# Sixteen turns instead of four in TensorE's loop body of the graph layers

## The chip, the cores and the metric

The kernel runs on one core of a Trainium2 chip. A core has five engines that run their own instruction streams and meet only through semaphores: TensorE (PE; PEld is the loading of its weights), VectorE (DVE), ScalarE (ACT), GpSimd (POOL) and SyncE (SP, which here only issues DMAs). The metric is the device time of one execution in microseconds. Before the change it was 8416.01 us, the median of three runs (8411.57 to 8440.42 us).

## The reference, cut to what matters

Four graph networks run one after another over 3125 nodes and 103125 directed edges, each followed by a layer norm of x plus its result. The change touches the first network alone, the one with four equal layers:

```python
h = h @ W_in + b_in
def layer(hc, p):                               # four times
    w1, b1, w2, b2, m1, c1, m2, c2 = p
    m = concatenate([hc[row], hc[col]], axis=1)
    m = silu(m @ w1 + b1)                       # one message per edge
    m = silu(m @ w2 + b2)
    agg = segment_sum(m, row, num_segments=N)
    z = concatenate([hc, agg], axis=1)
    z = silu(z @ m1 + c1) @ m2 + c2             # node update
    return hc + z
```

The second network (attention over the edges), the third (messages with edge features) and the fourth (a normalised sum) use other code. The third network runs through the same function as the layers, with other arguments.

## The kernel before, in words

**Tiles and turns.** The edges are sorted by node and padded to 832 tiles of 128 edges. One *turn* handles eight tiles, so a layer has 104 turns. In a turn the two node halves of a message are gathered and added up (`gather_p`: eight tiles through `ptab`, and four of them through `qs3` by two one-hot matmuls each), the second linear layer is applied, and the messages are summed by node into four PSUM banks through one-hot matmuls.

**Pipeline of a turn.** `edge_messages` (line 1237) writes one body per engine. Turn k of TensorE works on three eighths of the pipeline at once: it turns the sums of tile group k-4 around (line 1312, four transposes), gathers for group k-3 (lines 1484 to 1491), applies the second layer for group k-4 (lines 1338 and 1340), and sums group k-5 (line 1349, eight products). Before them it loads numbers into registers: which blocks the tiles of the group lie in (line 1452, once for the gathers and once for the sums) and the windows (line 1464). These registers address the operands of the matmuls. POOL fetches the rows of four tiles of a turn, three turns ahead (line 1286), DVE makes the one-hot matrices (lines 1397 to 1403) and the sums (lines 1413, 1419), ACT applies the two activations (lines 1366, 1378), SP fetches the keys (line 1258).

**Loops.** `turns` (line 128) lays the turns of one engine out. Some turns at the start and the end are written out one by one, with constants for all numbers (`Turn.fixed`). The others run in a hardware loop whose body holds `unroll` turns; there the turn's number is a register, and what depends on it is worked out from that register. The count of turns written out ahead of the loop is `lead` (8 here), rounded up to a multiple of `unroll`; the loop gets as many whole bodies as fit, the rest follows written out. Line 138 is the loop's own: its register and its branch back. Each engine has a loop of its own, and no engine waits for another at its branch; all of them have `unroll` = `AHEAD` = 4 before the change.

For n = 104, depth 5 and lead 8 that gives 8 turns ahead, 23 loop bodies of 4 turns and 9 turns behind, the last five of which only empty the pipeline. In each of the first 8 turns TensorE also runs eight matmuls that compute nothing (the call of `fill` in line 1300, the matmul in line 1293).

**Around the edge loop.** All engines meet before and after it. After it the sums are turned around (`turn_sums`), the nodes are updated (`node_stage`), and in layers 2 to 4 a part of the edge features of a later network is handled ahead of the loop (line 1801).

Of the kernel before, what the change touches and what calls it, by code (L numbers as in the profile page):

```python
# [52 lines left out]
AHEAD = 4  # L53
# [74 lines left out]
def turns(eng, n, depth, lead, body, unroll=2):  # L128

    total = n + depth  # L130
    lead = -(-lead // unroll) * unroll
    loops = (n - 1 - lead) // unroll
    if loops < 2:
        lead, loops = total, 0
    for t in range(lead):
        body(Turn(n, unroll, t, t % unroll, True))
    if loops:
        with eng.Fori(lead // unroll, lead // unroll + loops) as r:
            for j in range(unroll):
                body(Turn(n, unroll, r, j, False))  # L140
        for t in range(lead + loops * unroll, total):
            body(Turn(n, unroll, t, t % unroll, True))

def build(nc, x_in, src_in, dst_in, ea16, ea64, ea9, L0_W_in, L0_b_in, L0_eW1, L0_eb1, L0_eW2, L0_eb2, L0_nW1,
# [3 lines left out]
    with ExitStack() as ctx:  # L149
# [15 lines left out]
        pe, dve, act, pool, sp = nc.tensor, nc.vector, nc.scalar, nc.gpsimd, nc.sync  # L165
# [1071 lines left out]
        def edge_messages(o, numbers, local, feature=None, opening={}):  # L1237

            n = TILES[o] // W
# [9 lines left out]
            depth, lead = 5, 8  # L1249
# [40 lines left out]
            def messages_pe():  # L1290
                def fill(n_):
                    for _ in range(n_):
                        pe.matmul(bank[7][:, P:512], allonesb[:], allonesb[:].unsqueeze(1).broadcast_to([P, 3, P]),
                                  start=False, stop=True, skip_group_check=True)

                def turn(k):
                    if feature:
                        fill(6)
                    elif k.fixed and k.t < lead:
                        fill(8)  # L1300
                    if k.live(3):
                        of_tiles = numbers(k.i(3))
                    if k.live(5):
                        summed_in = blocks_of(pe, o, k.i(5))
                    if k.live(4):
                        i, j = k.i(4), k.buf(4)
                        pe.wait_ge(pre_done.sem, pre_done.n + i + 1)
                        if k.has(4, 1):
                            pe.wait_ge(silu1.sem, silu1.n + i)
                        pe.nop(nofuse=True)  # L1310
                        for q in range(GT):
                            ins = pe.transpose(bank[1][:, q * P:(q + 1) * P], pre_s[j][:, q * P:(q + 1) * P], ident[:])  # L1312
                        ins.then_inc(pre_turned.sem, 1)
                    if feature and k.live(3):
                        i, j = k.i(3), k.buf(3)
                        pe.wait_ge(feat_in[j].sem, feat_in[j].n + k.uses(3) * 16)
                        if k.has(3, 1):
                            pe.wait_ge(fe_kept.sem, fe_kept.n + i)
                        pe.nop(nofuse=True)
                        for c_ in range(2):  # L1320
                            ins = pe.transpose(bank[3][0:4 * FD, c_ * P:(c_ + 1) * P], fe[j][:, c_ * 4 * FD:(c_ + 1) * 4 * FD], ident[:])
                        ins.then_inc(fe_turned.sem, 1)
                    if k.live(3):
                        i, j = k.i(3), k.buf(3)
                        pe.wait_ge(oht_set.sem, oht_set.n + i + 1)
                        if feature:
                            pe.wait_ge(fe_kept.sem, fe_kept.n + i + 1)
                        if k.has(3, 1):
                            pe.wait_ge(pre_done.sem, pre_done.n + i)
                        pe.nop(nofuse=True)  # L1330
                        local(*of_tiles).then_inc(local_done.sem, 1)
                    if k.live(4):
                        i, j = k.i(4), k.buf(4)
                        pe.wait_ge(silu1.sem, silu1.n + i + 1)
                        if k.has(4, 1):
                            pe.wait_ge(silu2.sem, silu2.n + i)
                        pe.nop(nofuse=True)
                        pe.matmul(bank[2][:, :], onesb[:], b2[:].unsqueeze(1).broadcast_to([3, W, D]), start=True, stop=True)
                        for q in range(GT):
                            ins = pe.matmul(bank[2][:, q * P:(q + 1) * P], h1[:, q * P:(q + 1) * P], w2[:], start=False, stop=True,  # L1340
                                            skip_group_check=True)
                        ins.then_inc(second.sem, 1)
                    if k.live(5):
                        i, j = k.i(5), k.buf(5)
                        pe.wait_ge(silu2.sem, silu2.n + i + 1)
                        pe.wait_ge(oh_set.sem, oh_set.n + i + 1)
                        pe.nop(nofuse=True)
                        for t in range(W):
                            ins = pe.matmul(PS[:, bass.ds(summed_in[t] * D + SUMS, D)], ohs[j][:, t, :], msg[j][:, t * D:(t + 1) * D],  # L1349
                                            start=False, stop=True, skip_group_check=True)  # L1350
                        ins.then_inc(summed.sem, 1)

                for b in range(SUMS // 512, 8):
                    pe.matmul(bank[b][:, :], onesb[:], nullsb[:].unsqueeze(1).broadcast_to([3, W, D]), start=True, stop=True)
                turns(pe, n, depth, lead, turn, AHEAD)

            def messages_act():
                def turn(k):
# [70 lines left out]
            messages_sp()  # L1429
            messages_pool()  # L1430
            messages_pe()
            messages_act()
            messages_dve()
# [15 lines left out]
        def blocks_of(eng, o, i, tiles=W):  # L1449

            ng = tiles // PER[o]
            return nc.values_load_multi_w_load_instructions(
                blk[o][0:1, bass.ds(i * ng, ng)], engines=[eng.engine], min_val=0, max_val=NB - 1,
                skip_runtime_bounds_check_because="each counts those of the NB - 1 inner block ends that lie at or before its group")[1]
# [1284 lines left out]
```

## Time and profile before

| | |
|---|---|
| median of three runs | 8416.01 us |
| profiled execution, its own time | 8426.66 us |
| its span, first to last instruction | 8424.9 us |
| mean granted TensorE clock over the span | 0.921 |
| PE busy | 7018.4 us (83%) |
| PEld busy | 5778.9 us (69%) |
| POOL busy | 5464.3 us (65%) |
| DVE busy | 4528.4 us (54%) |
| ACT busy | 2652.8 us (31%) |

The stages follow each other: sorting and factors of the edges up to about 1580 us, the four layers from there to about 4500 us, the attention up to about 7100 us, the third network up to about 8240 us, the last sum behind it. A share of busy time over the whole span is a mean over stages with different limits; what follows is read in the layers' own windows.

### The profile page before, as it was taken

To read this page: it belongs to the slowest core of one execution; us is meant where nothing else is said; L and a number is where in the kernel's file an instruction comes from. 1 tells how busy PE (TensorE), PEld (TensorE's weight loads), DVE (VectorE), ACT (ScalarE), POOL (GpSimd) and SP (SyncE) were. 2 spreads that over 40 slices of the span, in tenths; PEclk is the share of its full clock that TensorE was granted. 3 is DMA by queue.
4 is the path that set the end of the run, shared out by engine and by line. 5 is a ranking of instruction groups with operands and counts; after the bars stand their busy time and mean duration, and the time that the engine had idled before them with its cause. 6 is when DMAs were issued, how large, how long until landed. Compare 5 with 4: busy or idle time off the path is not lost. (4 is left out here: it accounts for less than half of the span.)

```text
span 8424.9 us, 165210 instructions
## 1 busy us (share of the span) xinstructions
PE 7018.4 (83%) x44919; PEld 5778.9 (69%) x44920; DVE 4528.4 (54%) x9563; ACT 2652.8 (31%) x4990; POOL 5464.3 (65%) x5115
## 2 busy tenths in 40 slices
PE   0488788899989979999997999999996364888888
PEld 0244444599779968988996888888885363777773
DVE  8634100266556646655664888888888483222221
ACT  3344344211211111121112555555553471111110
POOL 0266666577667757776776777777776566777770
PEclk9888888899999989999998999999998796888988
DMA  8544444522342242223224888888886351222224
GB/s 263 171 161 173 158 169 174 124 85 85 75 105 85 85 95 85 84 68 103 84 85 106 238 244 243 239 242 246 243 237 154 93 163 52 61 63 61 63 55 168
DMA packets 744013, 1156.12 MB, mean 137 GB/s; under 512 B 291673, under 2 KB 459461, under 8 KB 736125
## 3 DMA queue, kind: packets, MB, share of 16 engines
q1 hardware_dynamic: 315433, 688.82, 26.4%
q0 software_dynamic: 173312, 258.47, 12.8%
q10 hardware_dynamic: 255058, 206.29, 9.1%
q8 instruction: 101, 1.65, 0.1%
q14 instruction: 109, 0.89, 0.0%
HBM read 871.38 MB, written 281.63 MB: 137 GB/s over the span
## 5 line engine op out<-in xcount | busy, mean ns | idle before, releaser
L1286 POOL DMA_INDIRECT gx_l<-xr,gi_l x2496 | 2650.4, 1062 | 1172.0 <-issue 572.6
L2044 PE MATMUL psum<-cw,xa 128*128 128x256 f32 x6656 | 1523.4, 385 | 19.1 <-DVE xa L2130 15.2
L2044 PEld LDWEIGHTS psum<-cw,xa 128*128 128x128 f32 x6656 | 1250.6, 192 | 231.4 <-issue 70.9
L879 POOL DMA_INDIRECT ein<-edge_rows,edge_at x832 | 807.9, 971 | 728.5 <-DMA edge_rows<-rows_e 305.6
L1178 POOL DMA_INDIRECT counts<-pair_n,pair_at x832 | 903.3, 1086 | 342.6 <-issue 234.7
L2031 POOL DMA_INDIRECT gx<-xr,gi x832 | 892.1, 1072 | 346.9 <-issue 245.9
L2101 ACT COPY xT<-psum 32x512 f32<-32x512 f32 x1664 | 955.7, 574 | 359.6 <-PE psum L2069 342.5
L1413 DVE TENSOR_REDUCE pre_s_l<-psum 128x128 f32<-128x384 f32 x832 | 425.4, 553 | 1056.0 <-PE psum L1491 1053.4
L1378 ACT ACTIVATE msg_l<-psum 128x512 f32<-128x512 f32 x520 | 310.5, 597 | 1827.0 <-PE psum L1340 1827.0
L1366 ACT ACTIVATE h_l<-psum 128x512 f32<-128x512 f32 x520 | 310.4, 597 | 1342.8 <-PE psum L1312 1267.6
L1488 PE MATMUL psum<-ptab,oht 128*128 x3328 | 626.6, 270 | 0.0
L1340 PE MATMUL psum<-w,h_l 128*128 128x128 f32 x4160 | 625.3, 295 | 0.0
L1340 PEld LDWEIGHTS psum<-w,h_l 128*128 128x128 f32 x4160 | 523.6, 197 | 123.1 <-issue 123.1
L2130 DVE TENSOR_TENSOR xa<-xT,shb 128x512 f32<-128x512 f32 x832 | 536.7, 687 | 35.2 <-DVE sh_last L2160 14.8
L1491 PE MATMUL psum<-qs,near_oht 128*128 x3328 | 551.2, 248 | 0.0
L1422 DVE TENSOR_TENSOR pre_s_l<-psum,gx_l 128x512 f32<-128x512 f32 x104 | 72.0, 692 | 823.0 <-DMA gx_l<-xr,gi_l 740.7
L1349 PE MATMUL psum<-msg_l,oh_b_l 128*128 128x64 f32 x4160 | 511.1, 278 | 0.0
L1349 PE MATMUL psum<-msg_l,oh 128*128 128x64 f32 x4160 | 510.9, 278 | 0.0
L1094 PE MATMUL psum<-kvw,ehid 128*128 128x256 f32 x1664 | 510.8, 460 | 0.0
L1488 PEld LDWEIGHTS psum<-ptab,oht 128*128 128x128 f32 x3328 | 509.5, 193 | 0.1
L1349 PEld LDWEIGHTS psum<-msg_l,oh_b_l 128*128 128x128 f32 x4160 | 503.9, 198 | 0.2 <-issue 0.2
L1349 PEld LDWEIGHTS psum<-msg_l,oh 128*128 128x128 f32 x4160 | 503.7, 198 | 0.0
(437 smaller groups left out, 11517.0 us busy)
## 6 DMA issues: line engine op xcount, KB each, us to landing
kr<-keyrow_s SPq DMA_DIRECT2D x416, 384.0 KB
slots<-eo SPq DMA_DIRECT2D x208, 568.0 KB, 2.9
wkv<-slots ACTq DMA_DIRECT2D x208, 568.0 KB
shb<-shT SPq DMA_DIRECT2D x1664, 64.0 KB
vtab<-kv ACTq DMA_DIRECT2D x208, 256.0 KB
v_in<-vtab SPq DMA_DIRECT2D x104, 512.0 KB, 3.5
counts<-zeros SPq DMA_DIRECT2D x25, 1600.0 KB, 7.0
gx_l<-xr,gi_l POOLq DMA_INDIRECT x2496, 2.4
```

The lines of the kernel that those rows point to most:

```text
L879: e_loaded[j][t // PAIR].at(pool.indirect_dma_start(ein[j][:, t, :], None, erow, bass.IndirectOffsetOnAxis(ap=edge_at[:, i * EW + t:i * EW ...
L1094: ins = pe.matmul(PS[:, lo * 512 + t * OKV:lo * 512 + (t + 1) * OKV], ehid[j][:, t * P:(t + 1) * P], kvw2[:], start=False, stop=True, skip ...
L1178: counted_in[j].at(pool.indirect_dma_start(counts.rearrange("(n a) -> n a", a=1), bass.IndirectOffsetOnAxis(ap=pair_at[:, c:c + 1], axis=0 ...
L1286: pool.indirect_dma_start(gx[j][:, c_, :], None, xr, bass.IndirectOffsetOnAxis(ap=gi[j][:, c_:c_ + 1], axis=0)).then_inc(rows_in[j][h].sem ...
L1340: ins = pe.matmul(bank[2][:, q * P:(q + 1) * P], h1[:, q * P:(q + 1) * P], w2[:], start=False, stop=True, skip_group_check=True)
L1349: ins = pe.matmul(PS[:, bass.ds(summed_in[t] * D + SUMS, D)], ohs[j][:, t, :], msg[j][:, t * D:(t + 1) * D], start=False, stop=True, skip_ ...
L1488: pe.matmul(PS[:, at:at + D], oht[:, (NEAR + t) * P:(NEAR + t + 1) * P], ptab[:, bass.ds(bl[NEAR + t] * D, D)], start=False, stop=True, sk ...
L1491: ins = pe.matmul(PS[:, at:at + 3 * D], near_oht[:, u, t * P:(t + 1) * P], qs3[:].rearrange("p b s f -> p (b s f)")[:, bass.ds((win[t] + u ...
L2031: pool.indirect_dma_start(gx2[r][:, t, :], None, xr2, bass.IndirectOffsetOnAxis(ap=gi1[j][:, t:t + 1], axis=0)).then_inc(rows_in1[r][h].se ...
L2044: ins = pe.matmul(bank[2 + p][:, t % 2 * OKV:(t % 2 + 1) * OKV], xa[j][:, c, t * P:(t + 1) * P], cw[:, c, :], start=c == 0, stop=c == KC - 1)
L2101: ins = act.copy(xT2[j][q * DQ:(q + 1) * DQ, h, :], bank[0][h * DQ:(h + 1) * DQ, :])
L2130: ins = dve.tensor_tensor(xa[j][:, c, :], xT2[j][:, c % 2, :], shb[j][:, c // 2, :], ALU.mult)
```

## The change

In `messages_pe` the last argument of `turns` becomes 16 for the network without edge features, which are the four layers. The third network keeps 4, and so do the loops of SP, POOL, ACT and DVE in the layers.

```diff
@@ -1352,7 +1352,7 @@
 
                 for b in range(SUMS // 512, 8):
                     pe.matmul(bank[b][:, :], onesb[:], nullsb[:].unsqueeze(1).broadcast_to([3, W, D]), start=True, stop=True)
-                turns(pe, n, depth, lead, turn, AHEAD)
+                turns(pe, n, depth, lead, turn, AHEAD if feature else 16)
 
             def messages_act():
```

By `turns` a layer of TensorE now has 16 turns ahead of the loop, 5 loop bodies of 16 turns and 13 turns behind it, against 8, 23 bodies of 4, and 9. The order of the matmuls is the same, turn by turn.

The first piece shows TensorE's order in the first layer before the change, at the end of the loop's body: the last product of the fourth turn (the name before `<-` is what is written, `msg_l` the messages, `oh` a one-hot matrix; `ISA` sets an address register), the loop's register and branch, and behind them the first turn that is written out.

```order
L1349 ISA
L1349 MATMUL psum<-msg_l,oh 128x64
L138 REGISTER_ALU
L138 COMPARE_AND_BRANCH
L1452 TENSOR_LOAD blk_s
L1464 TENSOR_LOAD window
L1452 TENSOR_LOAD blk_s
L1312 MATMUL psum<-ident,pre_s_l 128x128 x4
```

In this place the branch stood 232 rows behind the body's start; it now stands 916 rows behind it. The second piece is the difference at the end of what was the fourth and last turn of the body:

```order
 L1349 ISA
 L1349 MATMUL psum<-msg_l,oh 128x64
+L1452 ISA
+L1452 TENSOR_LOAD blk_s
+L1464 ISA
+L1464 TENSOR_LOAD window
+L1452 TENSOR_LOAD blk_s
+L1312 MATMUL psum<-ident,pre_s_l 128x128 x4
```

The fifth turn now follows the fourth without a branch; a turn in the body sets address registers ahead of its loads. The third piece is the difference behind the new place of the branch:

```order
 L138 REGISTER_ALU
 L138 COMPARE_AND_BRANCH
+L1452 TENSOR_LOAD blk_s
+L1464 TENSOR_LOAD window
+L1452 TENSOR_LOAD blk_s
+L1312 MATMUL psum<-ident,pre_s_l 128x128 x4
+L1484 ISA
+L1484 MATMUL psum<-ptab,oht 128x64
```

Turns that are written out have moved out of the loop, and their loads need no register set ahead. The rows of the other four engines are the same as before.

## Rows read from the trace of the kernel before

**Rows 1.** The page: busy us of each engine, share of the span, instructions.

```profile
PE 7018.4 (83%) x44919; PEld 5778.9 (69%) x44920; DVE 4528.4 (54%) x9563; ACT 2652.8 (31%) x4990; POOL 5464.3 (65%) x5115
```

**Rows 2.** Waits of PE, 1500 to 4600 us: total us, times, longest us.

```profile
PE psum L1312 <- issue: 70.3, 99, 4.3
PE psum L1338 <- ACT h_l L1366: 63.9, 7, 22.6
```

**Rows 3.** Windows: length, busy us (instructions) per engine, granted clock, DMA share, GB/s.

```profile
2400.00:2940.00 540.00, 525.66 (x4613) 486.35 (x4611) 339.06 (x783) 103.89 (x174) 386.39 (x348) 1.00 0.28 84
```

**Rows 4.** Line 138 by itself, 2400 to 2940 us: durations in ns, first and last start.

```profile
L138 POOLq COMPARE_BRANCH  x22: 44/50/50, 2416.1 to 2938.2; - x22
...
L138 PEldq COMPARE_BRANCH  x21: 215/215/215, 2419.4 to 2916.5; - x21
```

**Rows 5.** Line 138 by itself, 1655 to 2190 us.

```profile
L138 PEldq COMPARE_BRANCH  x21: 215/215/220, 1675.4 to 2169.9; - x21
```

**Rows 6.** Lines 1452 and 1464 by themselves, 2400 to 2940 us.

```profile
L1452 PEldq TENSOR_LOAD <-blk_s x174: 586/590/597, 2401.3 to 2936.5; - x174
...
L1464 PEldq TENSOR_LOAD <-window x87: 330/332/337, 2402.0 to 2936.1; - x87
```

**Rows 7.** Timeline of PE, 2690 to 2725 us: start, us, instructions [idle before].

```profile
2692.89 1.90 PE L1349 MATMUL psum<-msg_l,oh 128*128 128x64 f32 x16
2695.45 0.63 PE L1312 MATMUL psum<-ident,pre_s_l 128*128 128x128 f32 x4 [0.66 <-issue]
...
2701.59 0.63 PE L1312 MATMUL psum<-ident,pre_s_l 128*128 128x128 f32 x4
...
2707.61 0.63 PE L1312 MATMUL psum<-ident,pre_s_l 128*128 128x128 f32 x4
...
2713.61 0.63 PE L1312 MATMUL psum<-ident,pre_s_l 128*128 128x128 f32 x4
...
2720.30 0.63 PE L1312 MATMUL psum<-ident,pre_s_l 128*128 128x128 f32 x4 [0.61 <-issue]
```

**Rows 8.** Timeline of PE, 2941 to 2990 us, turns written out behind the loop.

```profile
2955.11 0.61 PE L1312 MATMUL psum<-ident,pre_s_l 128*128 128x128 f32 x4
...
2978.69 0.61 PE L1312 MATMUL psum<-ident,pre_s_l 128*128 128x128 f32 x4
```

**Rows 9.** DMA queues, whole span: packets, MB, share of 16 engines' time.

```profile
q8 instruction: 101, 1.65, 0.1%
```

**Rows 10.** DMA queues, 1660 to 2190 us, the whole list.

```profile
q1 hardware_dynamic: 12384, 33.82, 20.3%
q0 software_dynamic: 11008, 11.29, 8.6%
issues: line engine op xcount, KB each, median us to landing
```

**Rows 11.** DMA queues, 2941 to 2990 us, written-out turns.

```profile
q8 instruction: 4, 0.07, 0.5%
```

**Rows 12.** DMA queues, 1644 to 1648 us, one fetch.

```profile
q8 instruction: 1, 0.02, 1.9%
```

**Rows 13.** DMA issues: instructions, KB each, us to landing.

```profile
gx_l<-xr,gi_l POOLq DMA_INDIRECT x2496, 2.4
...
xr<-yst SPq DMA_DIRECT2D x12, 256.0 KB, 2.1
```

**Rows 14.** Timeline of PE in the attention stage, 5455 to 5480 us.

```profile
5456.14 0.60 PE L2069 MATMUL psum<-ident,gx 128*64 128x128 f32 x4
...
5463.88 1.05 PE L2060 MATMUL psum<-hT,oht 128*128 x8
5468.50 1.03 PE L2069 MATMUL psum<-ident,gx 128*64 128x128 f32 x4 [3.57 <-DMA gx<-xr,gi]
...
5477.33 1.05 PE L2060 MATMUL psum<-hT,oht 128*128 x8
```

**Rows 15.** Windows around that wait, columns as in group 3.

```profile
5468.00:5473.00 5.00, 4.50 (x16) 3.81 (x17) 2.44 (x6) 3.37 (x6) 3.78 (x5) 0.66 1.05 303
```

## The prediction

> **What bounds the kernel now.** I read the page first: PE is busy 7018.4 us, more than any other engine [rows 1]. That is a mean over stages, so I went to the layers. In the window 2400 to 2940 us of the second layer PE is busy 525.66 of 540 us, POOL 386.39, DVE 339.06, ACT 103.89, and the granted clock is 1.00, the 2.4 GHz level [rows 3]. PE sets the pace there, and the reader should look at what ends PE's idle time. The list of waits for all four layers says it: ahead of line 1312, the first matmul of a turn, PE is idle 70.3 us in 99 pieces, and "issue" ends them; no other engine does [rows 2]. The only other large one, 63.9 us in 7 pieces, lies where the layers begin and is not touched.
>
> The timeline shows where the pieces lie. Turns start at 2695.45, 2701.59, 2707.61, 2713.61 and 2720.30 us: 6.14, 6.02, 6.00 and 6.69 us apart, the long one with 0.61 us of idle time, and 2695.45 has 0.66 [rows 7]. So every fourth turn pays, and that is the loop's branch. What is behind it is the sequencer of PE, which runs a little ahead of the matmuls. At the start of a turn it does two loads of 590 ns and one of 332 ns [rows 6], 1.51 us in all, with register work between them; the 16 matmuls of line 1349 that are queued before them last 1.90 us (from 2692.89 to 2694.79; PE is then idle to 2695.45) [rows 7]. A turn inside the body just fits under this cover. At the branch 215 ns of branch [rows 4] and the loop's register work are added to the same chain, and it sticks out.
>
> **The change part by part.** *Branches removed.* Before, a layer has 23 bodies, so 22 taken branches; after, 5 bodies and 4. That is 18 less in each layer, 72 in all. The price of one is the period of a body less four settled turns. In the second layer 21 branches lie between 2419.4 and 2916.5 us [rows 4]: 497.1 / 20 = 24.855 us. Less 4 x 6.00 [rows 7] that is 0.855 us: 0.65 of idle time and the unsettled turns behind it. The first layer has 494.5 / 20 = 24.725 us [rows 5], so 0.725. The third and fourth I take as the second. 3 x 18 x 0.855 + 18 x 0.725 = 46.2 + 13.1 = 59 us.
>
> The Trainium skill's page "Advanced Engine Details and Errata", section "Control Flow Timing", gives a compare-and-branch about 108 ns. Here it is 215 on PE and 50 on POOL [rows 4], and by the page's figure 72 of them would be an estimated 8 us. The sum above goes by the period, which holds what the branch delays too.
>
> *Turns written out.* 12 more turns of each layer leave the loop (8 ahead, 4 behind). Behind the loop the written-out turns are (2978.69 - 2955.11) / 4 = 5.895 us apart [rows 8] against 6.00 settled in the body; they set no address registers ahead of their loads. 48 x 0.105 = 5 us. The sum so far is 64 us.
>
> *Is all of it on the path?* The other engines have lower shares: POOL, the next, issues 348 fetches in 386.39 us [rows 3], 1.11 us each, four per turn, 4.4 of 6 us. The written-out turns at 5.895 us already run at the faster pace. I count no loss.
>
> *The code itself.* This is the part whose price the trace does not show. TensorE's instructions are fetched by queue q8 in blocks of 1.65 MB / 101 = 16 KB [rows 9]. In written-out code 4 blocks come in 49 us, that is in 8.3 turns [rows 8, 11], so a turn needs about half a block. A body of four turns is then about 2 blocks, one of sixteen about 8 (by instructions rather more: 53 matmuls and as many weight loads a turn, 4613 and 4611 in 87 turns [rows 3], and some 34 of the sequencer, as the code has them, make 140, and 16 x 140 is near 2240). While the loop of four turns runs there is no q8 in the list at all [rows 10]: its two to three blocks stay where they are and the branch finds them. Nothing in the trace shows that four times as much stays. If it does not, each of the 4 x 4 = 16 branches back finds its block gone and PE waits for a fetch; the fetches inside the body are hidden, as in the written-out turns at 5.895 us. I take it that they are gone, since the largest body that is seen to stay is a quarter of this one.
>
> The Trainium skill's page "Runtime: NRT & Kernel Launch", section "Instruction fetch mechanics", speaks against the change in the same way: TensorE's instruction memory holds 128 KiB, 2048 instructions, refilled in 16 KiB blocks. The block size agrees with [rows 9], and by this figure sixteen turns would be just too long. The section also says that a taken branch out of a window of two blocks forces a fetch; by that the old body, over two blocks long, would fetch in each pass, and the trace shows none [rows 10]. There the measurement decides.
>
> *Price of one such wait.* Bounds from the nearest rows: at least the packet itself, 1.9% of 16 x 4 us = 1.2 us [rows 12]; at most a whole DMA from issue to landing, 2.4 us [rows 13], with the packet on top, 3.6 us. Below 1.2 there is no cover, since PE is idle at the branch already. I take 2.4 us: a fetch is asked for, read from HBM, written and reported like the fetches and the stores that land after 2.4 and 2.1 us [rows 13].
>
> *Clock.* With 0.65 of idle time left from before, PE would be idle about 3 us. In the attention stage a wait of 3.57 us was followed by a stretch in which the clock fell to the 1.2 GHz level: 0.66 granted in the 5 us around it [rows 15], transposes in 1.03 instead of 0.60 us, and from their start to line 2060 it took 5477.33 - 5468.50 = 8.83 us where it took 5463.88 - 5456.14 = 7.74 [rows 14]. That is 1.1 us more. The waits of 0.6 us now do not do this (clock 1.00 [rows 3]). So one branch back costs 2.4 + 1.1 = 3.5 us (from 1.2 without the clock to 3.6 + 1.1 = 4.7), and 16 of them 56 us (19 to 75).
>
> *Sum.* -64 + 56 = -8 us. The profiled execution took 8426.66 us, which would become 8419; it lies 10.7 us above the median of the runs, and against that median of 8416 I say 8408 us. The likeliest case's own range is 8416 - 64 + 19 = 8371 to 8416 - 64 + 75 = 8427.
>
> **The rivals.** *The long body stays.* Then nothing pays for the 64 us: 8416 - 64 = 8352 us. For it: bodies of two to three blocks stay without a single fetch [rows 10], so there is storage for more than the running block. Against it: four times that is not seen anywhere.
>
> *Two blocks are waited for one after the other (slower).* Place: the same 16 branches. In written-out code a block lasts about 12 us (49 / 4) [rows 11], and fetching ahead has all that time. After a branch to a block that is gone the running ahead starts anew, and where the head of the loop lies late in its block, the next block is due before it is there. Price: twice 2.4 us and twice the clock's 1.1 us, 7.0 us, 16 x 7.0 = 112 us; 8416 - 64 + 112 = 8464 us. It decides against the kernel beyond 0.5% when one branch costs over (64 + 42) / 16 = 6.6 us. For it: nothing in the trace shows how far ahead a fetch is asked for. Against it: a block's rest is on average half of 12 us, more than 2.4.
>
> *The pace passes to another engine.* With POOL at 4.4 us of busy time a turn and some waits of its own between fetches, a turn of 6.00 us could already be its limit; half of the 64 us would stay out, and with the fetches the time would be 8416 - 32 + 56 = 8440 us. Against it: the waits name no other engine [rows 2].
>
> **How the numbers follow.** The forecast (fetch at each branch back, rest hidden) 0.62, the body stays 0.20, two blocks 0.13, another engine 0.05. A measurement of this kernel tells about 0.5% from no change, 42 us: below 8374 is faster, above 8458 slower. Faster: 0.20 of the second case and 0.05 of the lower edge of the first; slower: the 0.13 and 0.01 besides; the rest, 0.61, is the same. The range from 8346 to 8440 holds the first two cases, whose times are 8352 and 8371 to 8427, and leaves the two-block case out.
>
> **What would show it.** In the profile of the changed kernel: 20 branches of PE at line 138 in the layers instead of 92; settled turns at 6.00 us in between; the q8 line, which is 101 packets now: about 154 if every block is fetched once and the long body stays (45 written turns a layer instead of 21, 4 x 24 x 0.55 = 53 more), about 300 if each pass of the body fetches its 8 to 9 blocks anew (4 x 4 x 9 more). At each of the 16 branches the idle time ahead of line 1312: 0.6 us if it stays, about 3 us by the forecast, over 5 us for two blocks; and the granted clock in the layers' windows, 1.00 if it stays, a little below it otherwise. I am wrong if there are about 150 packets, if the idle time at a branch is far from 3 us, or if line 1312 waits for POOL or DVE.

## The result, and the profile after

The changed kernel takes 8804.71 us, the median of four runs (8704.23 to 8852.47), beside 8413.79 us for the kernel before (8407.21 to 8440.42, four runs). The ratio is 1.041, with a 95% interval from 1.0376 to 1.0444; it leaves out the execution of 8852.47 us, which was in a slower state, and so lies below the ratio of the two medians. So the change makes the kernel slower by some 4%; the forecast was 8408 us, with a range from 8346 to 8440. The profiled execution is the fastest of the four: it took 8704.23 us, its span 8702.4, against a span of 8424.9 before. 277.5 us have to be accounted for in it; the median lies 100 us higher, and for the other three executions there is no trace.

The page of the kernel after, in the order of the page: the span, the busy times (before: [rows 1]), the clock granted in 40 slices, and the queue that fetches instructions (before: [rows 9]):

```profile
span 8702.4 us, 164670 instructions
...
PE 7308.0 (84%) x44919; PEld 6060.2 (70%) x44920; DVE 4518.3 (52%) x9563; ACT 2657.2 (31%) x4990; POOL 5509.4 (63%) x5115
...
PEclk6698888887999888889879899999999696888988
...
q8 instruction: 329, 5.39, 0.3%
```

The same 44919 matmuls keep PE busy for 7308.0 us instead of 7018.4, 290 us more. The matmuls are the same, and the mean granted clock over the span fell from 0.921 to 0.871 with them. So the page already suggests that most of the loss is a lower clock and not waiting. And 329 packets were fetched instead of 101.

The waits of PE after, 1500 to 4850 us (total us, times, longest us), to be held against [rows 2]:

```profile
PE psum L1312 <- issue: 75.2, 26, 4.6
PE psum L1338 <- ACT h_l L1366: 63.3, 7, 23.0
```

99 pieces have become 26, yet their sum has not fallen, because each is longer. The branch itself shows why, line 138 of the kernel after, 1600 to 4900 us (durations in ns, shortest, median and longest; first and last start), to be held against [rows 4]:

```profile
L138 PEldq COMPARE_BRANCH  x20: 83/3756/4162, 1777.2 to 4683.0; - x20
...
L138 POOLq COMPARE_BRANCH  x92: 44/50/55, 1655.0 to 4705.2; - x92
```

TensorE has 20 branches, as the edit says. Four of them (83 ns) leave the loop; the 16 that go back take 3351 to 4162 ns, where they took 215. POOL, whose loop was not touched, still takes 50 ns (median). Behind each of the 16 a q8 packet starts 0.9 to 1.6 us after the branch; ahead of line 1312 PE is then idle for 3.71 to 4.63 us, where it was 0.61 or 0.66 in [rows 7]. The mean of the 16 is 4.18 us.

What follows such a wait is the larger part. The timeline of PE after, lines 1349 and 1312 alone, around the second branch of the first layer (start, us, instructions, idle time before):

```profile
1882.37 1.90 PE L1349 MATMUL psum<-msg_l,oh 128*128 128x64 f32 x16
1888.09 0.63 PE L1312 MATMUL psum<-ident,pre_s_l 128*128 128x128 f32 x4 [3.83 <-issue]
...
1895.43 3.52 PE L1349 MATMUL psum<-msg_l,oh_b_l 128*128 128x64 f32 x16
1898.74 1.06 PE L1312 MATMUL psum<-ident,pre_s_l 128*128 128x128 f32 x4
...
1909.86 1.06 PE L1312 MATMUL psum<-ident,pre_s_l 128*128 128x128 f32 x4
...
1943.24 1.06 PE L1312 MATMUL psum<-ident,pre_s_l 128*128 128x128 f32 x4
...
1949.05 1.90 PE L1349 MATMUL psum<-msg_l,oh 128*128 128x64 f32 x16
1950.95 0.63 PE L1312 MATMUL psum<-ident,pre_s_l 128*128 128x128 f32 x4
...
1957.00 0.63 PE L1312 MATMUL psum<-ident,pre_s_l 128*128 128x128 f32 x4
```

The four transposes behind the wait still take 0.63 us. Then the sixteen products of line 1349 take 3.52 instead of 1.90, and a turn 11.12 us (1909.86 less 1898.74) instead of 6.05 at the end. No idle time stands there: TensorE has no gap, it is slow. The windows of the kernel after (columns as in [rows 3]) put the clock beside it: a stretch ahead of the first branch, the slow stretch behind the second, and a large part of each of the four layers.

```profile
1700.00:1776.00 76.00, 76.00 (x675) 70.76 (x673) 48.72 (x110) 14.94 (x25) 54.27 (x50) 1.00 0.30 90
...
1888.70:1946.70 58.00, 58.00 (x281) 54.15 (x279) 19.03 (x45) 6.57 (x11) 26.07 (x21) 0.50 0.16 47
...
1777.00:2300.00 523.00, 506.97 (x3739) 471.64 (x3739) 272.88 (x638) 84.53 (x142) 320.11 (x283) 0.82 0.25 72
2480.00:2990.00 510.00, 492.73 (x3915) 457.30 (x3912) 285.91 (x666) 87.84 (x147) 335.57 (x297) 0.89 0.26 77
3290.00:3800.00 510.00, 492.60 (x3717) 457.86 (x3717) 271.87 (x633) 83.63 (x140) 325.26 (x282) 0.85 0.25 74
4100.00:4700.00 600.00, 581.54 (x4478) 539.85 (x4477) 325.32 (x758) 100.96 (x169) 388.38 (x338) 0.86 0.25 76
```

For 58.00 us the granted clock is 0.50, the 1.2 GHz level, and PE is busy for all of the 58.00. By the trace's clock records such a stretch follows each of the 16 branches: 10.2, 58.0, 54.6 and 61.4 us in the first layer; 10.2, 20.5, 54.6 and 23.9 in the second; 47.8, 47.8, 13.7 and 54.6 in the third; 13.7, 88.7, 34.1 and 27.3 in the fourth. That is 621 us, 39 on average. A turn that takes 11.13 us (the mean of the three from 1909.86 to 1943.24) instead of 6.00 loses 5.13 / 11.13 = 0.46 us for each us at this level, 286 us in all.

The account: 64 us gained (taken over from the forecast, not read in this run), 16 x 3.6 = 58 us of added waiting, 286 us of lower clock: +280 us, against 277.5 in the spans. The loss does lie in the layers: from the first to the last start of line 1484, the gathers, it is 3162.0 us (1583.9 to 4745.9) instead of 2881.0 (1577.3 to 4458.3), 281 us more. 268 of these lie inside the four edge loops, so the account is some 12 us too high there.

### The profile page after: what moved, and what is told of

It is laid out like the page before. It is cut to its first block and busy times, and to the rows that moved or that the text cites. A ratio compares the mean times of both kernels' runs of the same rounds, so it can differ in the third digit from the quotient of the medians.

```text
span 8702.4 us, 164670 instructions
## 1 busy us (share of the span) xinstructions
PE 7308.0 (84%) x44919; PEld 6060.2 (70%) x44920; DVE 4518.3 (52%) x9563; ACT 2657.2 (31%) x4990; POOL 5509.4 (63%) x5115
## 5 line engine op out<-in xcount | busy, mean ns | idle before, releaser
L1286 POOL DMA_INDIRECT gx_l<-xr,gi_l x2496 | 2694.9, 1080 | 1411.4 <-issue 573.4
L1488 PE MATMUL psum<-ptab,oht 128*128 x3328 | 679.5, 289 | 0.0
L1340 PE MATMUL psum<-w,h_l 128*128 128x128 f32 x4160 | 676.6, 312 | 0.0
L1340 PEld LDWEIGHTS psum<-w,h_l 128*128 128x128 f32 x4160 | 569.1, 212 | 134.9 <-issue 134.9
L1491 PE MATMUL psum<-qs,near_oht 128*128 x3328 | 596.0, 264 | 0.0
L1488 PEld LDWEIGHTS psum<-ptab,oht 128*128 128x128 f32 x3328 | 565.0, 213 | 1.1
L1349 PE MATMUL psum<-msg_l,oh_b_l 128*128 128x64 f32 x4160 | 561.7, 295 | 0.0
L1349 PEld LDWEIGHTS psum<-msg_l,oh_b_l 128*128 128x128 f32 x4160 | 556.4, 215 | 0.2 <-issue 0.2
L1349 PE MATMUL psum<-msg_l,oh 128*128 128x64 f32 x4160 | 547.5, 290 | 0.0
L1484 PE MATMUL psum<-ptab,oht 128*128 x3328 | 529.4, 287 | 16.3 <-issue 15.4
L1349 PEld LDWEIGHTS psum<-msg_l,oh 128*128 128x128 f32 x4160 | 541.7, 210 | 0.0
```

The lines of the kernel that those rows point to most:

```text
L1286: pool.indirect_dma_start(gx[j][:, c_, :], None, xr, bass.IndirectOffsetOnAxis(ap=gi[j][:, c_:c_ + 1], axis=0)).then_inc(rows_in[j][h].sem ...
L1484: pe.matmul(PS[:, at:at + D], oht[:, t * P:(t + 1) * P], ptab[:, bass.ds(bl[t] * D, D)], start=t % 2 == 0, stop=True, skip_group_check=True)
L1488: pe.matmul(PS[:, at:at + D], oht[:, (NEAR + t) * P:(NEAR + t + 1) * P], ptab[:, bass.ds(bl[NEAR + t] * D, D)], start=False, stop=True, sk ...
L1491: ins = pe.matmul(PS[:, at:at + 3 * D], near_oht[:, u, t * P:(t + 1) * P], qs3[:].rearrange("p b s f -> p (b s f)")[:, bass.ds((win[t] + u ...
```

## The experiments

Theory: the fetch at the branch makes PE idle, and the idle time, not the fetch, lets the clock fall; how long it stays low hangs on what PE does next. Rivals: the fetch itself or the long body slows the matmuls; or the low clock has nothing to do with the idle time. Beside that, two questions: where does a body stop staying in place, and what is the gain alone? The kernel before was run along with each batch: medians 8410.86, 8417.11 and 8411.36 us.

### Eight turns, and no loop at all

```diff
-turns(pe, n, depth, lead, turn, AHEAD if feature else 16)
+turns(pe, n, depth, lead, turn, AHEAD if feature else 8)    # e1_eight
+turns(pe, n, depth, lead, turn, AHEAD if feature else n)    # e2_written_out
```

> TensorE's loop body holds eight turns, so a layer has 16 turns ahead of and behind the loop less than the changed kernel and 11 bodies, 10 taken branches instead of 22. Theory (the loss of sixteen turns is a block fetch at each taken branch, which holds the branch some 3.6 us longer, and above all the clock that falls to the 1.2 GHz level behind the idle time): eight turns are about 4.4 blocks of 16 KB; if they stay, a branch takes 215 ns as with four turns, the queue fetches about 119 blocks, the clock in the layers stays at 1.00, and the time falls by 3 x 12 x 0.855 + 12 x 0.725 + 2 = 41 us, to about 8373. Rival A (any longer body pays, storage ends at three blocks): 40 taken branches each with a fetch, about 8414 - 41 + 40 x 20 = 9170 us. Rival B (longer loop code is slower by itself, no matter where it lies): between before and the changed kernel, about 8500 us.

> All 109 turns of a layer on TensorE are written out; there is no loop and no taken branch on TensorE in the layers, and about seven times the code of a layer is fetched once. Theory: no branch, so no block is ever gone; fetching ahead is hidden; turns run at 5.9 us. 3 x 22 x 0.855 + 22 x 0.725 = 72 us of branches and 4 x 92 x 0.105 = 39 us of settled turns go, about 8303 us, about 295 blocks fetched, clock 1.00 in the layers. Rival B (the fetches themselves cost, branch or not): no gain, with about as many fetches as the changed kernel has (329) the time stays near 8700 to 8800 us.

Measured: 8374.75 us with eight turns (8365.45 to 8385.06, ratio 0.996, 0.9946 to 0.9975) and 8299.82 us written out (8292.44 to 8315.97, ratio 0.9876, 0.9855 to 0.9896). Line 138 and the instruction queue of the kernel with eight turns (the list includes some later branches):

```profile
L138 PEldq COMPARE_BRANCH  x52: 83/215/237, 1667.7 to 4870.0; - x52
...
q8 instruction: 119, 1.95, 0.1%
```

Its body is 1124 instructions long, 4.4 blocks, and every branch back takes 215 to 237 ns; the idle time at it is 0.51 to 0.91 us. Without the loop, the turns of the first layer stand 5.89 us apart, four transposes after four transposes:

```profile
1904.82 0.61 PE L1312 MATMUL psum<-ident,pre_s_l 128*128 128x128 f32 x4
...
1910.71 0.60 PE L1312 MATMUL psum<-ident,pre_s_l 128*128 128x128 f32 x4
```

289 blocks are fetched there, nearly as many as in the changed kernel, one after the other, and TensorE does not wait for them. So the fetching costs nothing here as long as no branch stands in front of it, and the gain of the branches is as large as worked out. This is also the fastest version of all: 1.2% below the kernel before.

### Idle time without a fetch

Eight turns again, and at the body's end 40 waits that are passed at once, each with an empty instruction behind it: the sequencer is late, but no code is missing.

```diff
+if not k.fixed and not feature and k.j == k.u - 1:
+    for m in range(40):
+        pe.wait_ge(e_turned.sem, 100 + m)
+        pe.nop(nofuse=True)
```

> Eight turns in the body, which stay (8375 us without the edit, 215 ns a branch, no fetch in the loop), and at the end of each body 40 waits for a semaphore that was passed long ago, which hold TensorE's sequencer some 3.6 us ahead of the branch. TensorE idles there about as long as at a branch of the sixteen-turn body, but nothing is fetched. Theory (the idle time alone brings the clock down, and the low level lasts): the clock falls behind nearly every one of the 44 bodies; 8375 + 44 x 3.6 = 8533 us for the waits alone, and more by 0.46 us for each us at the low level, at 20 to 40 us per body 400 to 800 us, in all 8900 to 9300 us. Rival (the fetch or the jump to a block that is gone brings the clock down): clock 1.00 in the layers and about 8533 us.

Measured: 9299.98 us (9264.87 and 9335.09, ratio 1.1054, 1.0998 to 1.111). Its branch, its instruction queue and its waits of PE from 1600 to 4760 us, then lines 1349 and 1312 behind a branch of the second layer, and the windows of the slow stretch and of the one after it:

```profile
L138 PEldq COMPARE_BRANCH  x39: 76/215/233, 1676.2 to 4876.6; - x39
...
q8 instruction: 119, 1.95, 0.1%
...
PE psum L1312 <- issue: 196.3, 49, 5.1
...
2862.60 1.09 PE L1312 MATMUL psum<-ident,pre_s_l 128*128 128x128 f32 x4 [4.96 <-issue]
...
2870.45 3.51 PE L1349 MATMUL psum<-msg_l,oh_b_l 128*128 128x64 f32 x16
2873.76 1.06 PE L1312 MATMUL psum<-ident,pre_s_l 128*128 128x128 f32 x4
...
2861.00:2887.50 26.50, 24.90 (x120) 23.39 (x121) 7.61 (x18) 2.99 (x5) 11.54 (x10) 0.50 0.15 42
2888.00:2922.00 34.00, 34.00 (x300) 31.54 (x300) 22.06 (x54) 6.57 (x11) 22.63 (x21) 1.00 0.24 78
```

119 packets and 215 ns: nothing is fetched at the branch. The idle time of 4.96 us is there, and with it the 1.2 GHz level, with turns of 11.16 us. This settles the first question: the idle time alone brings the low clock, and neither the fetch nor the length of the body is needed. Each of the 40 branches back has a wait of this kind (3.1 to 5.1 us), and behind each of them the clock is at this level. Typical stretches are 51.2 us in the first layer and 27.3 in the second and third; the fourth holds one of 180.9 us. The time is at the upper end of what the theory gave (8900 to 9300 us).

### Filling the idle time ahead of the branch

Sixteen turns, and ten float32 matmuls of 384 columns that compute nothing at the body's end, so that PE has work while the block comes.

```diff
+if not k.fixed and not feature and k.j == k.u - 1:
+    for _ in range(10):
+        pe.matmul(bank[7][:, P:512], ones[:], ident[:]..., start=False, stop=True, ...)
```

> Sixteen turns in the body as in the changed kernel, and at the end of each body ten matmuls that compute nothing used (float32, 384 columns each, about 6.4 us together at the high clock), queued ahead of the branch, so that TensorE works while the branch waits for its block. Theory (most of the loss is the clock): the branches still take 3.9 us and 329 blocks are fetched, but the clock stays at 1.00 in the layers; each of 20 bodies costs the 6.4 us of fill instead of about 4.2 us idle and 18 us of low clock: 8414 - 64 + 20 x 6.4 = 8478 us, some 300 us below the changed kernel although it has more work. Rival (the low clock has another cause than the idle time at the branch, such as the refetching): the clock stays low for as long as in the changed kernel and the time rises by the fill, to about 8800 + 128 = 8930 us.

Measured: 8572.48 us (8554.89 to 8595.32, ratio 1.0202, 1.0177 to 1.0228). Line 138, the fill (line 1354 here) with the transposes behind it, and the window from this branch to the next:

```profile
L138 PEldq COMPARE_BRANCH  x23: 76/4337/5130, 1772.7 to 4885.2; - x23
...
2084.11 6.67 PE L1354 MATMUL psum<-ident,ones 128*128 128x384 f32 x20
2092.09 0.63 PE L1312 MATMUL psum<-ident,pre_s_l 128*128 128x128 f32 x4 [1.30 <-issue]
...
2084.00:2190.00 106.00, 104.58 (x876) 94.16 (x876) 63.26 (x145) 19.12 (x32) 75.15 (x67) 1.00 0.26 83
```

The branch waits for its block as before, 3.6 to 5.1 us, but PE is idle for 0.2 to 1.75 us only, and the clock stays at 1.00 behind 14 of the 16 branches. It falls behind the other two, 140 us in all instead of 621. The slowest execution (8595.32 us) is 109 us below the fastest of the changed kernel (8704.23), although the 20 bodies execute 20 x 6.67 = 133 us of useless matmuls. It came out 94 us above the theory's figure: two low stretches and the idle time that was left were not in it. It is far from the rival's.

### Filling behind the branch

Now the idle time stays, and PE's work behind it is another: sixteen bf16 matmuls of 384 columns as the first thing in the body.

```diff
+elif not k.fixed and k.j == 0:
+    fill(16)
```

> Sixteen turns in the body as in the changed kernel, and at the start of each body's first turn, behind the branch, sixteen matmuls of 384 columns in bf16 that compute nothing used (the kernel's own filler). The idle time at the branch stays. Theory, refined (how long the clock stays low depends on what TensorE does then: the turns alone do not bring it back soon, long matmuls do): the low stretches behind the branch get shorter than the 10 to 89 us of the changed kernel, about 14 us, and the time falls in spite of the filler, to about 8350 + 16 x (3.9 + 5 + 6) = 8590 us. Rival (the length of the low stretch does not depend on the work): 8805 + 16 x 4.5 = about 8880 us.

Measured: 8501.61 us (8451.9 to 8592.73, ratio 1.0141, 1.0079 to 1.0203). The timeline around the fourth branch of the first layer (the fill is line 1293, the transposes line 1314 here), and the windows of the fill and of the rest up to the next branch:

```profile
2082.51 1.90 PE L1351 MATMUL psum<-msg_l,oh 128*128 128x64 f32 x16
2086.35 4.44 PE L1293 MATMUL psum<-allonesb 128*128 128x384 bf16 x16 [1.95 <-issue]
2090.63 0.60 PE L1314 MATMUL psum<-ident,pre_s_l 128*128 128x128 f32 x4
...
2086.50:2089.90 3.40, 3.40 (x12) 1.62 (x11) 0.00 (x0) 0.00 (x0) 1.89 (x2) 0.51 0.29 73
2090.00:2184.00 94.00, 93.89 (x829) 87.03 (x827) 58.20 (x135) 18.52 (x31) 63.61 (x59) 1.00 0.27 84
```

The clock still falls, behind 15 of 16 branches, but it is back before the fill has ended: 3.4 us each, 51 us in all. The turn behind takes 6 us. The time is 88 us below the theory's figure (8590), which had taken a longer wait and a longer low stretch, and far below the rival's. The idle time is shorter too here, 1.5 to 1.95 us, presumably since the fill needs no register loads; that it still brings the low level shows that less than 4 us is enough. That the short wait is what makes the low stretch short is ruled out by the next run: seven of its waits are as short, 1.4 to 2.0 us, and behind five of these the layers' own matmuls ran for 34 to 68 us at the low level. So what TensorE does after the wait sets how long the low level lasts. Whether it is the columns of the fill, its type or its one set of weights was not separated.

### A hint ahead of the branch

```diff
-turns(pe, n, depth, lead, turn, AHEAD if feature else 16)
+turns(pe, n, depth, lead, turn, AHEAD if feature else 16, None if feature else
+      lambda a, b_: nc.Fori(a, b_, engines=OrderedEngineSet([pe.engine]), hint_back_edge=True))
```

 Rival B (fetching the body anew costs by itself): near 8700 to 8800 us as without the hint. If the hint has no effect, branches stay at 3.9 us and nothing is decided.

Measured: 8597.8 us (8566.29 to 8637.91, ratio 1.0211, 1.0181 to 1.0241), a miss: 248 us above what full hiding would have given. The branch (line 139 here), the transposes behind the second branch of the first layer with the window of the low stretch that follows, and a window that starts in the long low stretch behind the third:

```profile
L139 PEldq COMPARE_BRANCH  x21: 87/1358/2467, 1775.1 to 4882.1; - x21
...
1908.45 0.63 PE L1313 MATMUL psum<-ident,pre_s_l 128*128 128x128 f32 x4 [1.68 <-issue]
...
1909.70:1943.80 34.10, 34.10 (x166) 31.79 (x165) 11.42 (x27) 3.67 (x7) 17.08 (x14) 0.50 0.17 49
...
2085.00:2184.00 99.00, 98.98 (x547) 92.23 (x546) 39.10 (x95) 12.54 (x21) 50.02 (x40) 0.59 0.18 54
```

The packet now starts 0.2 to 1.9 us ahead of the branch instead of 1 us behind it, so the branch falls from 3.8 to 1.4 us and PE's idle time to 1.2 to 3.0 us. That is a good half of the wait, and it is not enough: behind 12 of the 16 branches the clock still falls, 543 us in all.

### How long may a body be?

```diff
-turns(pe, n, depth, lead, turn, AHEAD if feature else 16)
+turns(pe, n, depth, lead, turn, AHEAD if feature else 14)    # e6_fourteen
+turns(pe, n, depth, lead, turn, AHEAD if feature else 12)    # e7_twelve
+turns(..., 12, ... nc.Fori(..., head_slot={pe.engine: 0}))   # e9: head at a block's start
+turns(..., 12, ... nc.Fori(..., head_slot={pe.engine: 128})) # e10: head in its middle
```

> Fourteen turns in the body, about 1964 instructions or 7.7 blocks, 5 taken branches a layer less one. Where does the storage end? If 7.7 blocks do not stay: branches of 3.9 us, some 22 us each with the clock, 20 of them: 8414 - 60 + 440 = about 8790 us, over 300 blocks fetched. If they stay: about 8355 us and about 145 blocks.

> Twelve turns in the body, about 1683 instructions or 6.6 blocks, 6 taken branches a layer. If 6.6 blocks do not stay: 24 branches of some 22 us each with the clock, 8414 - 56 + 528 = about 8890 us, over 300 blocks fetched. If they stay: about 8358 us, about 135 blocks, 215 ns a branch.

Fourteen turns, 1966 instructions, took 8954.37 us (8926.43 and 8982.31, ratio 1.0643), slower than sixteen (ratio 1.041), having one branch back more in each layer: all 20 take 3.3 to 4.9 us. That is some 160 us above the 8790 expected, with low stretches of up to 133 us. Twelve turns, 1686 instructions, took 8636.57 and 8820.02 us, and within one execution the layers differ. Line 138 of the kernel with twelve turns, layer by layer (83 ns is the branch that leaves the loop):

```profile
L138 PEldq COMPARE_BRANCH  x7: 83/3781/4093, 1725.1 to 2436.0; - x7
...
L138 PEldq COMPARE_BRANCH  x7: 83/215/237, 2732.5 to 3169.9; - x7
...
L138 PEldq COMPARE_BRANCH  x7: 83/3552/3841, 3467.0 to 4083.9; - x7
...
L138 PEldq COMPARE_BRANCH  x7: 83/215/231, 4364.4 to 4801.9; - x7
```

The same body stays in layers 2 and 4 and is fetched again in 1 and 3. It is 6.6 blocks of 256 instructions long, so by where its head lies in a block it touches seven or eight of them. The next two runs set that place by hand.

> Twelve turns in the body, as before, with the loop's first instruction placed at the start of a 16 KB block in every layer. With twelve turns and the place left to chance, two of the four layers fetched at each branch and two did not. By a count of the program's instructions a body of twelve turns has 1686, 6.6 blocks, and touches seven or eight blocks, by where its head lies. Theory (seven blocks stay, eight do not, since one is kept for the block fetched ahead or under way): at the start of a block the body touches seven, and all four layers stay: 24 branches of 215 ns, clock 1.00, about 8358 us. Rival (the two layers differed for another reason, the code ahead of them or chance): two layers, or some, still fetch, 8500 to 8800 us.

> The same body of twelve turns, its head placed in the middle of a 16 KB block (instruction 128 of 256) in every layer, so that it touches eight blocks: (128 + 1686) / 256 = 7.1. Theory: all four layers fetch at each of their 6 branches: 24 branches of about 3.9 us and a low clock behind each, 8358 + 24 x 22 = about 8890 us. Rival: the same as with the head at the start of a block.

With the head at a block's start, seven blocks touched: 8354.52 us (8344.62 and 8364.41, ratio 0.9935, 0.9915 to 0.9955), 137 packets in the whole run. With the head in the middle, eight blocks: 8847.01 and 8991.46 us, 309 packets. Line 139 of the one and of the other, 1600 to 4900 us:

```profile
L139 PEldq COMPARE_BRANCH  x41: 83/215/328, 1646.8 to 4890.2; - x41
```

```profile
L139 PEldq COMPARE_BRANCH  x31: 83/4417/5122, 1663.0 to 4888.5; - x31
```

128 instructions of shift make the same loop some 490 us slower, going by the quicker of the two executions (8847.01 less 8354.52). With eight blocks 19 of the 24 branches back fetch and 5 do not (225 to 237 ns), so eight is the edge. What decides there was not found, and the theory's reason, one place kept for a block under way, was not tested.

### The third network written out too

```diff
-turns(pe, n, depth, lead, turn, AHEAD if feature else n)
+turns(pe, n, depth, lead, turn, n)
```

> TensorE's turns written out in the layers (8300 us by itself) and in the third network too, whose loop of four turns stays as it was in the other runs. There TensorE waits for ACT, DVE and fetched rows in each turn. Theory (written-out code pays only where TensorE's sequencer sets the pace, that is where the idle time at the branch is ended by issue): no difference to the layers alone, 8290 to 8310 us. Rival (each removed branch gives its 0.855 us anywhere): 22 branches, some 20 us less, 8280 us.

Measured: 8326.36 us (8309.15 to 8327.96, ratio 0.9895, 0.9879 to 0.9912); the interval overlaps that of the layers alone (0.9855 to 0.9896). There is no gain. The trace goes further: the third network takes 1100.8 us there from the first to the last of its own gather products (line 2578), against 1066.1 with the layers alone written out, and the granted clock in that stretch is 0.85 instead of 0.88. So what its branches cost, if anything, is less than what the writing out lost there, and why it lost stays open.

## Why the prediction was wrong

**Branches removed and turns written out, -64 us: right.** Three kernels that keep this gain and have no wait for code came out where the same prices, set off against 8414 us, put them: 8375 against 8373 (eight turns), 8300 against 8303 (written out), 8355 against 8358 (twelve, head at a block's start).

**No other engine takes the pace over: right.** In the list of waits line 1312 still waits for "issue" alone; the written-out kernel runs its turns at 5.89 us.

**The long body does not stay: right.** 20 branches, 16 of them with a fetch, 329 packets where about 300 were given for this case and 154 for the other. The reason for the choice (the largest body seen to stay was a quarter of this one) was weak, so that the choice came true is in part luck: bodies of twice and three times the old length do stay. The Trainium skill, "Runtime: NRT & Kernel Launch", section "Instruction fetch mechanics", gives TensorE 128 KiB, eight blocks of 16 KiB; the runs come near it, as a body that touches seven blocks stays, one that touches eight mostly does not (19 of 24 branches fetch), and those of fourteen turns (eight or nine) and sixteen (nine or ten) never did. Its window of two blocks does not agree with the body of eight turns, 4.4 blocks, that fetched nothing; there the measurement decides.

**Two blocks one after the other: right to leave it out.** The later blocks of a pass come 4 and 9 us behind the branch, under the turns that run by then.

**Price of one wait, 2.4 us: mis-sized.** It measured 3.6 (idle 4.2 less 0.6), the upper bound of the term. The step took the time of a data transfer from issue to landing for the whole wait. A packet starts 1.0 us after the branch, and the branch ends 3.4 to 4.2 us after it began; what fills the rest was not resolved. This is worth 16 x 1.2 = 19 us.

**Clock, 1.1 us for each wait: this step failed.** It measured 286 / 16 = 17.9 us. That the clock falls behind a wait of this length was read rightly from the attention stage [rows 14, 15]. What was taken over with it is how long it stays there: 3.4 us in that row (0.66 granted over 5 us), 10 to 89 us, 39 on average, behind the 16 branches. The matmuls that follow the wait are others (256 columns wide in most cases there, 64 and 128 in the layers). The lower end of the range had no clock price at all and the upper end the same 1.1 us, so the range had no bound for the one cost that came to decide. The idle-only kernel shows it with the layers' own matmuls (mostly 27 to 51 us behind each wait), the fill behind the branch with wide ones (3.4 us).

A nearer row stood in the trace of the kernel before. At the start of the fourth layer, in a turn written out ahead of the loop, line 1312 waits for "issue" too, and the layers' own matmuls follow (timeline of PE, then the window, columns as in [rows 3]):

```profile
3812.87 1.09 PE L1312 MATMUL psum<-ident,pre_s_l 128*128 128x128 f32 x4 [2.84 <-issue]
...
3820.72 3.51 PE L1349 MATMUL psum<-msg_l,oh 128*128 128x64 f32 x16
3824.02 2.60 PE L1293 MATMUL psum<-allonesb 128*128 128x384 bf16 x8
3826.46 0.60 PE L1312 MATMUL psum<-ident,pre_s_l 128*128 128x128 f32 x4
...
3812.70:3826.40 13.70, 13.53 (x61) 11.61 (x62) 1.60 (x5) 1.19 (x2) 6.66 (x8) 0.50 0.42 88
```

A wait of 2.84 us, shorter than the one forecast, is followed by a whole turn at the 1.2 GHz level, and the clock is back only as the fill of line 1293 ends; the turns inside the loop have no such fill. 13.70 us at 0.46 are 6.3 us a wait, so an estimate from this row adds 16 x 5.2 = 83 us to the forecast, some 8490 us: beyond the 8458 from which it counted as slower, and still only a lower bound where no fill follows.

**What would show it.** Of the signs named, the branches and the settled turns came as written, and the packets nearly so (329 beside about 300). The idle time (4.2 instead of about 3 us) and above all the clock (0.82 to 0.89 in the layers instead of "a little below" 1.00) did not.

## What to carry to other kernels

A loop body of TensorE may grow only as long as all the blocks of code that it touches stay in place, seven of 16 KB here; beyond that write the loop out in full, since code fetched in order cost nothing here and only the branch back waited. A short idle time of TensorE is not priced by its own length: ask at which clock the work behind it runs, and for how long. Look for a wait that is followed by the same kind of matmuls, not for the nearest one of the same length, and see what ended the low stretch there; if no row shows it, carry the whole length of that work at the low level as the upper bound. More matmul busy time at the same count of matmuls, with a lower granted clock beside it, is what tells a lower clock from a longer wait on the page.

## What the runs showed of the hardware

- TensorE at the 1.2 GHz level can stay there with no gap in its work: 58.00 us busy out of 58.00, granted 0.50, up to 88.7 us behind one wait of 4.5 us in the changed kernel, and 133.1 us behind one of 3.98 us with fourteen turns. Sixteen wide bf16 matmuls ended it within 3.4 us; what ends it among the layers' own matmuls was not found, and the lengths vary from branch to branch under the same work, from 10.2 to 88.7 us. The times of the changed kernel also vary more than those of the kernel before (148 us between its runs, against 33). That the one makes the other is not shown: the granted clock over the whole span was 0.871, 0.858, 0.875 and 0.871 in the executions of 8704, 8790, 8820 and 8852 us.
- Idle times of 0.5 to 0.9 us at a branch left the clock at 1.00; so did 0.2 to 1.75 us, behind wide matmuls, in 14 of 16 cases. 1.2 to 3.0 us brought it down in 12 of 16, 1.5 to 1.95 us ahead of the fill in 15 of 16, and 3.7 us and more each time in the changed kernel.
- A taken branch to code that is gone takes 3.3 to 5.1 us instead of 0.215; told of the target ahead, 0.7 to 2.5.
